# Cross attention and feed-forward layer: each transpose of probabilities as two of 64 queries, on the two row halves of the array

## The chip, the core and the metric

The kernel runs on one core of a Trainium2 chip. The core has a matrix engine (TensorE, PE in the profile, its weight loads PEld), a vector engine (VectorE, DVE), an activation engine (ScalarE, ACT), a general engine (GpSimd, POOL) and a queue for transfers (SyncE, SP). The metric is the device time of one execution in microseconds, lower is better. Before the change it is 312.67 us, the median of 3 runs (312.05 to 313.82).

## What is computed

Eight sequences of 256 rows and 256 features attend to a context of 77 rows each, with 16 heads of 64, and then go through a gated feed-forward block of width 768. Cut to what matters:

```
x = x + xattn(layernorm(x), ctx)             # x (8, 256, 256), ctx (8, 77, 256)
    xn = layernorm(x, gamma, beta); q = xn @ w_q; k, v = split(ctx @ w_kv)
    scores = (q * 64**-0.5) k^T               # per head: 256 queries x 77 keys
    attn = softmax(scores); out = (attn @ v) @ w_out + b_out, times tanh(gate)
x = x + ffn(layernorm(x))                    # silu(x wg) * (x wu), then wd
```

All inputs and the output are 32-bit.

## The kernel before

The work is one loop over the 8 sequences (rounds b = 0 to 7), after a start that loads the weights, transposes them and folds w_q with the keys. In one round the attention of sequence b is computed beside the feed-forward block of sequence b-1. The order on each engine is written out by hand in strings at the head of the file. For TensorE it is

```
PE_ORDER = "T0 S2 T1 X1T S3 V0 XT G0 G1 G2 T2 G3 S0 T3 G4 G5 V1 S1 O0 O1 D0 D1".split()
```

S0 to S3 are the scores of a unit, u = 2g + t: half the heads (g, 8 heads) by half the queries (t, 128 queries). The softmax of a unit runs on VectorE (maxima, subtraction, sums, reciprocals), ScalarE (exponentials, E0 to E3) and GpSimd (the product with the reciprocal sums, P0 to P3, line 1125), and leaves `probs[:, u, :]`: 128 queries on the partitions, 8 heads x 77 keys along them.

T0 to T3 are the stages that change (`transpose_probs`, lines 738 to 755). The product with the values needs keys on the partitions, so TensorE transposes each head's 128 x 77 block through the identity: the probabilities are the stationary operand (a weight load of 77 columns), the identity of 128 columns streams past. Eight heads make eight transposes a stage; four go to PSUM bank 4 and four to bank 5 (`ps_p` is these two banks), and each four end with one step of the semaphore `pt_done`. ScalarE (`copy_pt`, C0 to C3 in its order) waits for each step and copies that bank to `pt`, [77 keys, 8 heads, 256 queries]. There are 8 rounds x 4 stages = 32 such stages.

V0 and V1 (`values`, lines 757 to 769) multiply the values with `pt` once both query halves of a head group are copied. They write the same two banks, in 64-column halves of the array (line 767). ScalarE and VectorE take the result out as `o_hi` and `o_lo`; the step `olo_done` of VectorE frees the two banks for the next T. The other TensorE stages are X1T and XT (transposes of normalised rows, lines 790 and 781), G0 to G5 (gate and up products, line 821), O0 and O1 (output projection, lines 882 to 886), and D0 and D1 (down projection, lines 866 and 869). The start has one more form that matters here: the products at line 656 use 64 rows of the array each and alternate between its two row halves and between two banks. ScalarE's order around the copies is `C0 C1 E2 X1 O0` and later `t2 h0 C2 Tb t3 h1 C3 h2 t4 E0 h3 O1`, where t are tanh, h the rounded parts of the hidden rows and Tb a rounding copy of 1.24 us.

Of the kernel before, what the change touches and what calls it, by code (L numbers as in the profile page):

```python
# [30 lines left out]
P = 128  # L31
# [47 lines left out]
def xattn_ffn_kernel(nc, x, ctx_in, ln_gamma, ln_beta, w_q, w_kv, w_out, b_out, gate,  # L79
                     w_gate, w_up, w_down, out):  # L80
    B, S, D = x.shape
    K = ctx_in.shape[1]
# [8 lines left out]
    HG = HEADS // 2  # L91
    HB = HG // 2
# [5 lines left out]
    NU = 2 * NT  # L98
# [16 lines left out]
    with whole:  # L115
        def sem(name):
            return whole.enter_context(nc.semaphore(name))

        def sb(name, shape, dt=F32, where=whole):
            return where.enter_context(nc.sbuf_tensor(name, shape, dt))  # L120
# [9 lines left out]
        ident = sb("ident", [P, P])  # L130
# [56 lines left out]
        probs = sb("probs", [P, NU, GK])  # L187
# [6 lines left out]
        pt = sb("pt", [K, HG, Q])  # L194
# [27 lines left out]
        ps_p = ps[:, 4:6, :]  # L222
# [25 lines left out]
        scores_done, pt_done, pv_done = sem("scores_done"), sem("pt_done"), sem("pv_done")  # L248
# [4 lines left out]
        olo_done, x2lo_done, gated, hid_done = sem("olo_done"), sem("x2lo_done"), sem("gated"), sem("hid_done")  # L253
# [5 lines left out]
        exp_done, pt_copied, ohi_done = sem("exp_done"), sem("pt_copied"), sem("ohi_done")  # L259
# [32 lines left out]
        def wait(eng, s, value):  # L292

            if isinstance(value, int) and value <= 0:
                return
            eng.wait_ge(s, value)
# [53 lines left out]
        def evacuated(eng, n):  # L350

            if n in by_act:
                eng.wait_ge(s_act, by_act[n])
            if n in by_dve:
                eng.wait_ge(s_dve, by_dve[n])
# [61 lines left out]
        def v_slot(r):  # L417

            return r if r < VS else VS - 2
# [185 lines left out]
        def _(pe):  # L605
# [132 lines left out]
            def transpose_probs(b, g, t):  # L738

                u = NT * g + t  # L740
                pe.wait_ge(probs_done, NU * b + u + 1)
                if isinstance(b, int) and b == 0 and u == 0:
                    for at in (4, 5):
                        evacuated(pe, last_v - V_BANKS[::-1].index(at))
                for q in range(2):
                    m = 2 * t + q
                    if m < 2:
                        wait(pe, olo_done, NU * b + 2 * g + m - 1)
                    else:
                        pe.wait_ge(pt_copied, 8 * b + 4 * g + m - 1)  # L750
                    for h in range(HB):
                        hh = q * HB + h
                        ins = nc.tensor.transpose(ps_p[0:K, m % 2, h * P:(h + 1) * P],  # L753
                                                  probs[:, u, hh * K:(hh + 1) * K], ident[:])
                    ins.then_inc(pt_done, 1)

            def values(b, g):

# [130 lines left out]
            def stages_of(general):  # L889
                stages = {"X1T": ("ffn", transpose_x1), "XT": ("next", transpose_x)}  # L890
                for u in range(NU):
                    stages[f"S{u}"] = ("next" if u < HOISTED else "now", scores, u)
                    stages[f"T{u}"] = ("now", transpose_probs, u // NT, u % NT)
                for t in range(NT):
                    stages[f"V{t}"] = ("now", values, t)
                    stages[f"D{t}"] = ("ffn", down, t, general)
                    stages[f"O{t}"] = ("now", project, t)
                for f in range(FC):
                    stages[f"G{f}"] = ("ffn", gate_up, f, general)
                stages["job"], stages["fill"] = job, lambda name: job(stand_in[name])  # L900
                for t in range(NT):
                    stages["x" + "ab"[t]] = ("start", transpose_x1_tile, t)
                    stages["d" + "ab"[t]] = ("start", down_tile, t, general)
                    for f in range(FC):
                        stages["g" + "ab"[t] + str(f)] = ("start", gate_up_tile, t, f, general)
                stages["FL"] = ("start", transpose_largest)
                return stages
# [14 lines left out]
        def _(act):  # L922
# [41 lines left out]
            def copy_pt(b, g, t):  # L964
                for q in range(2):
                    m = 4 * g + 2 * t + q
                    act.wait_ge(pt_done, 8 * b + m + 1)
                    if t == 0 and q == 0:
                        wait(act, pv_done, NU * b + 2 * g)
                        if isinstance(b, int) and b == 0 and g == 0:  # L970
                            for row in range(RC):
                                if v_slot(row) < 2:
                                    act.wait_ge(s_vrow[row], 16)
                    nc.scalar.copy(pt[:, q * HB:(q + 1) * HB, t * P:(t + 1) * P],  # L974
                                   ps_p[0:K, m % 2, :].rearrange("k (h q) -> k h q", h=HB)).then_inc(pt_copied, 1)

            def copy_o(b, g):
                for i in range(2):
# [76 lines left out]
            for u in range(NU):  # L1055
                stages[f"E{u}"] = ("next" if u < HOISTED else "now", exponentials, u)
                stages[f"C{u}"] = ("now", copy_pt, u // NT, u % NT)
# [401 lines left out]
```

## Time and profile before

| what | value |
|---|---|
| runs | 313.82, 312.05, 312.67 us; median 312.67 |
| profiled execution | span 310.2 us from the first to the last instruction; the profile holds no time of its own beside it, so the median stands 2.5 us above the span |
| TensorE busy | 297.7 us, 96% of the span |
| VectorE, ScalarE, GpSimd busy | 76%, 55%, 54% |
| granted TensorE clock | 2.4 GHz, the higher level, throughout |
| transposes of probabilities (line 753) | 256 matmuls of 128 columns, 7.5% of the chain that ended last |

Read it so: a row of the page's fifth part or of a grouped view is one line of the kernel on one engine, with its count, busy time and mean duration. The duration of one matmul (some 273 ns for a transpose) is its latency; matmuls overlap, so what one costs in a row of many is the distance between starts, which the timeline and the chain show. The chain is the series of pieces that ended last, each released by the one before it. Its pieces are placed at the ends of instructions, the timeline at their starts, so the same stage stands some 0.17 us later in the chain.

### The profile page before, as it was taken

To read this page: it belongs to the slowest core of one execution; us is meant where nothing else is said; L and a number is where in the kernel's file an instruction comes from. 1 tells how busy PE (TensorE), PEld (TensorE's weight loads), DVE (VectorE), ACT (ScalarE), POOL (GpSimd) and SP (SyncE) were. 2 spreads that over 40 slices of the span, in tenths; PEclk is the share of its full clock that TensorE was granted. 3 is DMA by queue.
4 is the path that set the end of the run, shared out by engine and by line. 5 is a ranking of instruction groups with operands and counts; after the bars stand their busy time and mean duration, and the time that the engine had idled before them with its cause. 6 is when DMAs were issued, how large, how long until landed. Compare 5 with 4: busy or idle time off the path is not lost.

```text
span 310.2 us, 6453 instructions
## 1 busy us (share of the span) xinstructions
PE 297.7 (96%) x2399; PEld 275.6 (89%) x2399; DVE 235.3 (76%) x622; ACT 171.7 (55%) x338; POOL 166.8 (54%) x170
## 2 busy tenths in 40 slices
PE   8899999997989999999999999999999999989896
PEld 7798978786988899989898989898999889978896
DVE  1298897686789788877977787878788878785873
ACT  4365884667328724952595359427843771465142
POOL 2381763357857680966296448726770768045042
PEclk9999999999999999999999999999999999999999
DMA  7993154512522022020202020201020101200001
GB/s 190 385 367 106 37 174 173 178 51 104 162 82 72 8 71 68 0 61 20 68 2 74 1 70 2 74 34 36 2 77 34 35 3 41 68 2 0 2 1 69
DMA packets 16314, 23.29 MB, mean 75 GB/s; under 512 B 1634, under 2 KB 13898, under 8 KB 16282
## 3 DMA queue, kind: packets, MB, share of 16 engines
q1 hardware_dynamic: 16282, 22.85, 22.8%
q8 instruction: 21, 0.34, 0.5%
q14 instruction: 11, 0.09, 0.1%
HBM read 15.87 MB, written 4.62 MB: 66 GB/s over the span
## 4 chain that ended last, share of the span: by engine, by line
PE 87%; DVE 3%; POOL 3%; ACT 2%; issue 2%; DMA 1%; POOLq 0%; DVEq 0%; ACTq 0%; SPq 0%
PE ps L821 12%; PE ps L767 9%; PE ps L753 7%; PE ps L727 6%; PE ps L735 5%; PE ps L731 5%; PE ps L882 5%; PE ps L886 5%; PE ps L883 5%; PE ps L656 4%; PE ps L840 3%; PE ps L866 3%; PE ps L869 3%; PE ps L664 2%; PE ps L666 1%
## 5 line engine op out<-in xcount | busy, mean ns | idle before, releaser
L1125 POOL TENSOR_TENSOR probs<-probs,total 128x616 f32<-128x616 f32 x32 | 39.0, 1218 | 71.0 <-DVE total L1260 71.0
L974 ACT COPY pt<-ps 77x512 f32<-77x512 f32 x64 | 34.1, 583 | 48.3 <-PE ps L753 48.3
L1132 POOL TENSOR_TENSOR t_lo<-t_all,t_hi 128x1232 fp32r<-128x1232 f32 x16 | 45.6, 2850 | 4.7 <-ACT t_hi L999 4.7
L1143 POOL TENSOR_TENSOR h_lo<-hid,h_hi 128x256 fp32r<-128x256 f32 x42 | 30.9, 735 | 28.8 <-ACT h_hi L1051 28.8
L753 PE MATMUL ps<-ident,probs 128*77 128x128 f32 x256 | 33.3, 273 | 3.2 <-POOL probs L1125 2.7
L882 PE MATMUL ps<-wo_hi,o_hi 128*128 128x256 f32 x128 | 36.4, 284 | 0.0
L883 PE MATMUL ps<-wo_lo,o_hi 128*128 128x256 f32 x128 | 36.1, 282 | 0.0
L886 PE MATMUL ps<-wo_hi,o_lo 128*128 128x256 f32 x128 | 36.0, 281 | 0.0
L1243 DVE TENSOR_REDUCE top<-ps 128x4 f32<-128x308 f32 x64 | 28.7, 473 | 8.5 <-PE ps L735 8.3
L753 PEld LDWEIGHTS ps<-ident,probs 128*77 128x77 f32 x256 | 29.5, 147 | 4.1 <-POOL probs L1125 3.2
L767 PE MATMUL ps<-pt,v 77*64 77x256 f32 x256 | 31.2, 385 | 0.0
L727 PE MATMUL ps<-t_hi,xn_hi 128*128 128x308 f32 x128 | 30.7, 321 | 0.0
L987 ACT CAST o_hi<-ps 128x512 fp32r<-128x512 f32 x32 | 18.8, 586 | 21.4 <-PE ps L767 21.4
L1257 DVE TENSOR_REDUCE total<-probs 128x8 f32<-128x616 f32 x32 | 25.2, 788 | 6.5 <-ACT probs L962 6.0
L962 ACT ACTIVATE probs<-probs 128x616 f32<-128x616 f32 x32 | 22.9, 716 | 12.5 <-DVE probs L1248 12.5
L735 PE MATMUL ps<-t_hi,xn_lo 128*128 128x308 f32 x128 | 28.5, 303 | 0.0
L731 PE MATMUL ps<-t_lo,xn_hi 128*128 128x308 f32 x128 | 28.3, 302 | 0.0
L1268 DVE TENSOR_TENSOR o_lo<-ps,o_hi 128x512 fp32r<-128x512 f32 x32 | 21.3, 687 | 8.3 <-ACT o_hi L987 8.3
L1248 DVE TENSOR_TENSOR probs<-ps,top 128x308 f32<-128x308 f32 x64 | 27.3, 469 | 0.0
L1284 DVE SCALAR_TENSOR_TENSOR hid<-tanh_g,ps 128x256 f32<-128x256 f32 x42 | 17.0, 406 | 11.3 <-POOL h_lo L1143 5.9
L767 PEld LDWEIGHTS ps<-pt,v 77*64 77x64 f32 x256 | 17.0, 136 | 9.5 <-issue 1.5
L882 PEld LDWEIGHTS ps<-wo_hi,o_hi 128*128 128x128 f32 x128 | 24.0, 187 | 0.7 <-issue 0.4
(152 smaller groups left out, 817.9 us busy)
## 6 DMA issues: line engine op xcount, KB each, us to landing
v<-v_scratch SPq DMA_DIRECT2D x8, 308.0 KB
x_ln<-in_x SPq DMA_DIRECT2D x8, 256.0 KB, 4.0
v_scratch<-v_out SPq DMA_DIRECT2D x4, 512.0 KB, 2.9
stream<-in_x SPq DMA_DIRECT2D x8, 256.0 KB, 2.7
x_rooms<-in_x SPq DMA_DIRECT2D x7, 256.0 KB, 8.2
out<-stream SPq DMA_DIRECT2D x7, 256.0 KB, 2.2
wk_raw<-in_L_xattn_w_kv SPq DMA_DIRECT2D x4, 256.0 KB, 5.2
wq_raw<-in_L_xattn_w_q SPq DMA_DIRECT2D x1, 1024.0 KB, 8.1
```

What stands on the lines that cost most here:

```text
L727: mm(o, xn_hi[:, c, qs], t_hi[:, c, cols], start=c == 0, stop=False)
L731: mm(o, xn_hi[:, c, qs], t_lo[:, c, cols], start=False, stop=False)
L735: ins = mm(o, xn_lo[:, c, qs], t_hi[:, c, cols], start=False, stop=c == DC - 1)
L753: ins = nc.tensor.transpose(ps_p[0:K, m % 2, h * P:(h + 1) * P], probs[:, u, hh * K:(hh + 1) * K], ident[:])
L767: ins = mm(ps_p[e * DH:(e + 1) * DH, i, pair * Q:(pair + 1) * Q], v[:, gh * DH:(gh + 1) * DH], pt[:, h, :], start=True, stop=True)
L821: ins = mm(o[:, at:at + Q], whole(w[:, c, fs], general), whole(x2[:, c, :], general), start=x2 is x2_hi and c == 0, stop=x2 is x2_lo and c ...
L882: mm(o, o_hi[:, i, ts], wo_hi[:, i, :], start=i == 0, stop=False)
L883: mm(o, o_hi[:, i, ts], wo_lo[:, i, :], start=False, stop=False)
L886: ins = mm(o, o_lo[:, i, ts], wo_hi[:, i, :], start=False, stop=i == IC - 1)
L974: nc.scalar.copy(pt[:, q * HB:(q + 1) * HB, t * P:(t + 1) * P], ps_p[0:K, m % 2, :].rearrange("k (h q) -> k h q", h=HB)).then_inc(pt_copie ...
L1125: nc.gpsimd.tensor_tensor(p, p, total[:, u, :].unsqueeze(2).to_broadcast([P, HG, K]), ALU.mult).then_inc(probs_done, 1)
L1132: nc.gpsimd.tensor_tensor(t_lo[:, :, cols], t_all[:, :, n, cols], t_hi[:, :, cols].bitcast(F32), ALU.subtract).then_inc(tlo_done, 1)
```

## The change

Each transpose of 128 queries becomes two of 64 queries. The first takes partitions 0 to 63 of the probabilities (row half 0 of the array) and writes bank 4, the second partitions 64 to 127 (row half 1) and writes bank 5; the two alternate through the eight heads. Each bank then holds all eight heads of 64 queries instead of four heads of 128. Both steps of `pt_done` come with the last head's pair. The wait at the start of a T stage is now for both banks at once. ScalarE's two copies keep their places and their 512 elements per partition, with eight runs of 64 in `pt` instead of four runs of 128.

```
-                for q in range(2):
-                    m = 2 * t + q
-                    if m < 2:
-                        wait(pe, olo_done, NU * b + 2 * g + m - 1)
-                    else:
-                        pe.wait_ge(pt_copied, 8 * b + 4 * g + m - 1)
-                    for h in range(HB):
-                        hh = q * HB + h
-                        ins = nc.tensor.transpose(ps_p[0:K, m % 2, h * P:(h + 1) * P],
-                                                  probs[:, u, hh * K:(hh + 1) * K], ident[:])
-                    ins.then_inc(pt_done, 1)
+                if t == 0:
+                    wait(pe, olo_done, NU * b + 2 * g)
+                else:
+                    pe.wait_ge(pt_copied, 8 * b + 4 * g + 2)
+                for h in range(HG):
+                    for r in range(2):
+                        half = slice(r * P // 2, (r + 1) * P // 2)
+                        ins = nc.tensor.transpose(ps_p[0:K, r, h * P // 2:(h + 1) * P // 2],
+                                                  probs[half, u, h * K:(h + 1) * K], ident[half, half])
+                        if h == HG - 1:
+                            ins.then_inc(pt_done, 1)
...
-                    nc.scalar.copy(pt[:, q * HB:(q + 1) * HB, t * P:(t + 1) * P],
-                                   ps_p[0:K, m % 2, :].rearrange("k (h q) -> k h q", h=HB)).then_inc(pt_copied, 1)
+                    first = t * P + q * P // 2
+                    nc.scalar.copy(pt[:, :, first:first + P // 2],
+                                   ps_p[0:K, q, :].rearrange("k (h q) -> k h q", h=HG)).then_inc(pt_copied, 1)
```

On TensorE, this is stage T1 of one round and what follows it (line 753 before and line 752 after are the transposes, L735 the end of S2, L790 the stage X1T):

```order
 L735 MATMUL ps<-t_hi,xn_lo 128x308 x2
-L753 MATMUL ps<-ident,probs 77x128 [waits pt_copied,probs_done]
-L753 MATMUL ps<-ident,probs 77x128 x3
-L753 MATMUL ps<-ident,probs 77x128 [waits pt_copied]
-L753 MATMUL ps<-ident,probs 77x128 x3
+L752 MATMUL ps<-ident,probs 77x64 [waits pt_copied,probs_done]
+L752 MATMUL ps<-ident,probs 77x64 x15
 L790 MATMUL ps<-ident,x_hat 128x128 [waits x1hat_done]
```

Eight matmuls of 128 columns become sixteen of 64, and the wait in the middle moves to the front of the stage. Nothing else moves on this engine.

On ScalarE, before the change, from the copies C0 and C1 to the copy of o_hi (L962 is E2, L1021 is X1):

```order
L974 COPY pt<-ps 77x4x128 [waits pv_done,pt_done]
L974 COPY pt<-ps 77x4x128 [waits pt_done] x3
L962 ACTIVATE probs<-probs 128x616 [waits sub_done]
L1021 CAST x_hi<-ps 128x512 [waits x2t_done]
L987 CAST o_hi<-ps 128x512 [waits proj_done,pv_done]
```

and after it:

```order
L975 COPY pt<-ps 77x8x64 [waits pv_done,pt_done]
L975 COPY pt<-ps 77x8x64 [waits pt_done] x3
L962 ACTIVATE probs<-probs 128x616 [waits sub_done]
L1022 CAST x_hi<-ps 128x512 [waits x2t_done]
L988 CAST o_hi<-ps 128x512 [waits proj_done,pv_done]
```

The order and the waits are the same; only the shape of the copies is new, and the two steps that they wait for now come together.

## Rows read from the trace of the kernel before

**Rows 1.** The page: its head, busy shares of the engines, granted clock.
```profile
span 310.2 us, 6453 instructions
PE 297.7 (96%) x2399; PEld 275.6 (89%) x2399; DVE 235.3 (76%) x622; ACT 171.7 (55%) x338; POOL 166.8 (54%) x170
PEclk9999999999999999999999999999999999999999
```

**Rows 2.** Busy time in one round: us, PE, PEld, DVE, ACT, POOL, clock, DMA.
```profile
117.49:147.04 29.55, 29.55 (x242) 27.59 (x241) 23.84 (x65) 17.18 (x34) 17.23 (x14) 1.00 0.13 39
```

**Rows 3.** The chain that ended last, around T0: start us, us, what.
```profile
117.54 0.12 PE ps L869
117.66 0.87 PE ps L753 x8
118.53 0.28 PE ps L727 x2
```

**Rows 4.** Groups by form: operands, shapes, count, busy us, mean ns, idle before.
```profile
L753 PE MATMUL ps<-ident,probs 128*77 128x128 f32 x256 | 33.3, 273 | 3.2 <-POOL probs L1125 2.7 <-issue 0.5
...
L753 PEld LDWEIGHTS ps<-ident,probs 128*77 128x77 f32 x256 | 29.5, 147 | 4.1 <-POOL probs L1125 3.2 <-issue 0.9
...
L727 PEld LDWEIGHTS ps<-t_hi,xn_hi 128*128 128x128 f32 x128 | 20.3, 189 | 2.9 <-issue 2.7
...
L656 PEld LDWEIGHTS ps<-kt_hi,wqt_hi 64*128 64x128 f32 x64 | 6.3, 185 | 1.4 <-issue 1.1 <-DVE t_all L1186 0.3
...
L790 PEld LDWEIGHTS ps<-ident,x_hat 128*128 128x128 f32 x28 | 3.2, 141 | 1.3 <-DVE x_hat L1356 1.3
...
L695 PEld LDWEIGHTS ps<-ident,largest_row 128*1 128x1 f32 x1 | 0.1, 82 | 0.0
```

**Rows 5.** Timeline where row halves begin (line 656): start us, us, what.
```profile
24.97 0.30 PE L636 MATMUL ps<-ct_hi,wk_lo 128*128 128x308 f32 x1
25.20 0.19 PEld L656 LDWEIGHTS ps<-kt_hi,wqt_hi 64*128 64x128 f32 x2 [0.18 <-issue]
25.20 0.41 PE L656 MATMUL ps<-kt_hi,wqt_hi 64*128 64x308 f32 x2
...
25.45 0.31 PE L656 MATMUL ps<-kt_hi,wqt_lo 64*128 64x308 f32 x2
```

**Rows 6.** The chain: row halves (L656), and the last round's tiles (L840).
```profile
27.05 12.84 PE ps L656 x174
...
292.30 5.31 PE ps L840 x48
```

**Rows 7.** Timeline around V1 (line 767), which uses column halves.
```profile
134.45 0.40 PE L821 MATMUL ps<-x_lo,wu 128*128 128x256 f32 x2
134.78 1.95 PE L767 MATMUL ps<-pt,v 77*64 77x256 f32 x16
136.66 0.55 PE L727 MATMUL ps<-t_hi,xn_hi 128*128 128x308 f32 x2
137.04 0.44 PE L731 MATMUL ps<-t_lo,xn_hi 128*128 128x308 f32 x2
```

**Rows 8.** Timeline of TensorE, T0 to V0.
```profile
117.49 1.04 PE L753 MATMUL ps<-ident,probs 128*77 128x128 f32 x8
...
120.07 1.03 PE L753 MATMUL ps<-ident,probs 128*77 128x128 f32 x8
...
123.17 1.95 PE L767 MATMUL ps<-pt,v 77*64 77x256 f32 x16
```

**Rows 9.** Timeline of ScalarE: the copies C0, C1 and C3.
```profile
118.13 1.07 ACT L974 COPY pt<-ps 77x512 f32<-77x512 f32 x2 [4.49 <-PE ps L753]
120.70 1.06 ACT L974 COPY pt<-ps 77x512 f32<-77x512 f32 x2 [1.50 <-PE ps L753]
...
132.53 1.06 ACT L974 COPY pt<-ps 77x512 f32<-77x512 f32 x2 [0.61 <-PE ps L753]
```

**Rows 10.** Timeline: a T stage that waited for its probabilities (round 0, T3).
```profile
74.19 1.10 PE L753 MATMUL ps<-ident,probs 128*77 128x128 f32 x8 [1.77 <-POOL probs L1125]
```

## The prediction

> **What bounds the kernel now.** I read the page first: TensorE is busy for 96% of the span, the next engine for 76%, and the granted clock is at its higher level, 2.4 GHz, in every slice [rows 1]. Then the table of one round: from one T0 to the next are 29.55 us, and TensorE is busy for all of them [rows 2]. So in the steady rounds each nanosecond added to or taken from TensorE's stream moves the end, and another engine matters only if it makes TensorE wait. Third, the chain around T0: the last product of D1, 0.87 us for eight transposes, then S2, with no gap between them [rows 3]. One transpose is worth 0.87/8 = 0.109 us there, although one lasts 273 ns [rows 4]: that is latency, and it overlaps.
>
> **What a transpose is made of.** The groups by form give its two halves. The weight load of 77 columns lasts 147 ns and one of a single column 82 ns, so the array is occupied for 147 - 82 = 65 ns; the same subtraction gives 107 ns for the load of 128 rounded columns (189 ns) and 59 ns for the load of 128 columns in X1T (141 ns) [rows 4]. The load of 65 ns fits beside 0.109 us of moving columns, so the 128 moving columns set the pace now. With 64 columns the moving part is an estimated 0.109/2 = 0.055 us, less than the load, which keeps its 77 columns. So the load becomes the bound of each half.
>
> **Do two halves overlap?** The start of the program has the nearest case: line 656 works on 64 rows at a time, alternating between row halves and banks. There 174 matmuls take 12.84 us of the chain, 0.148 us a pair [rows 6], and the undisturbed step from a pair to the next in the timeline is 0.14 us, as for one full-height matmul of the same 308 columns at the rate of S2, 0.28 us for two [rows 3, 5]. The load of a half lasts 185 ns, no shorter than a full one [rows 4]; two of them one after the other would be over 0.2 us, so they ran side by side. I take the same for the transposes. Where a load alone sets the pace, at line 840, 48 matmuls take 5.31 us, 0.111 us each for loads of 107 ns [rows 6]; that adds 4 ns. My step from pair to pair is therefore 65 + 4 = 69 ns, against 109 ns for the one transpose that the pair replaces. Its bounds are 55 ns, if only the columns counted, and 109 ns, if two halves of a transpose shared what one uses now.
>
> **What entering and leaving the half mode costs.** This is the other side of the sum. At line 656 the first load in halves starts 0.23 us after the last full-height matmul where the step would have been 0.14 us: 0.09 us in which the array runs empty. Then the first matmul needs its weights, which nothing covers: the next pair starts at 25.45, 0.25 us after 25.20 and again 0.11 us more than 0.14 us [rows 5]. V1, in column halves, shows both ends: from G5's last two to V1's first is 0.33 us where two such matmuls are worth 0.24 us, 0.09 us lost at the entry; at the exit the first two of S1 take 0.38 us where the chain has 0.28 us, so 0.10 us for the uncovered load of 107 ns [rows 3, 7]. The drain at the exit I take equal to that at the entry, 0.10 us: V1's 16 matmuls take 136.66 - 134.78 = 1.88 us, room for it, but no row separates it. Now these T stages have no such cost [rows 3].
>
> The Trainium skill, "TensorEngine Tiling (Array Packing)", Key Properties, says that changing the tiling mode, unlike changing the tile, drains the engine. It gives no price; by that rule alone the change pays 64 drains and the sum could have either sign. The trace agrees, with 0.09 us at each of the two entries above.
>
> **The sum for a stage.** After the change, from the end of the previous matmul's slot to the first covered slot of the next stage: 0.09 (drain) + 0.065 (first load) + 7 x 0.069 (steps to the eighth pair) + 0.055 (its columns) + 0.10 (drain) + the next stage's first load. For T0, T2 and T3, followed by rounded operands, that load is 0.107 and the sum 0.90 us, against 0.87: +0.03. For T1, followed by X1T, the load is 0.059 and the sum 0.85: -0.02. A round gives 3 x 0.03 - 0.02 = +0.07 us, eight rounds +0.5 us. Three stages begin after TensorE stood idle (the first T0, and T3 in the first and in the last round). There the drain is over and the first load is uncovered already, as in 1.10 us instead of 1.04 [rows 8, 10], so each is 0.09 + 0.065 = 0.155 us better than summed: -0.5 us. What is left is zero. The span stays 310.2 us, and the median, 2.5 us above it, 312.7 us.
>
> **What it moves on ScalarE.** Before, the copy of bank 4 starts beside the second four transposes, 118.13 for a T0 at 117.49, and both copies take 1.06 us [rows 8, 9]. After, both banks are ready only at the end: last pair at 0.09 + 0.065 + 0.483 = 0.64 us from the stage's slot, its latency an estimated 273 - 54 = 219 ns, and the same 0.04 us to the copy as now, so at 0.90 instead of 0.64 us. The copies move by 0.26 us, to 118.39 and their end to 119.45. T1, which now waits for both at its start, stands at 120.07: 0.6 us to spare. V0 needs C1's by 123.17 and gets them at 120.70 + 0.26 + 1.06 = 122.02. V1 needs C3's by 134.78 and gets them at 132.53 + 0.26 + 1.06 = 133.85 [rows 7 to 9]. I cost this at nothing. If the cover were gone, each of the 16 stages T1 and T3 would wait for what exceeds its margin; the copies have the same 512 elements, and would each have to take half as long again before the first margin is used up. The merged wait of T0 and T2 on the freed banks is for results that are several microseconds old.
>
> **Rivals.**
> *The halves do not overlap (slower).* The place is the sixteen matmuls inside each stage. If a 32-bit transpose needs the array or its reads for itself, a pair costs at least the 109 ns of one transpose now, and 2 x 69 = 138 ns if loads and columns queue up. That is 7 x 0.040 = 0.28 us or 7 x 0.069 = 0.48 us a stage, 9 or 15.5 us in 32 stages: 322 or 328 us. It decides against the change from a pair step of about 69 + 7 ns on, where 32 x 7 x 7 ns = 1.6 us. For it speaks that no row shows a transpose in halves; against it, that line 656 overlaps in row halves and line 767, on the same 32-bit type as the transposes, in column halves. 0.13.
> *Half steps (slower).* Pair steps of 77 to 95 ns, or drains of 0.15 us around a transpose: 32 x 7 x 8 to 26 ns is 1.8 to 5.8 us, 314.5 to 318.5 us. The second load of a pair and the second end, which no row above prices, push this way. 0.15.
> *Only the columns count (faster).* Step 55 ns: 32 x 7 x 14 ns = 3.1 us less, 309.6 us; drains of 0.06 us in place of 0.09 and 0.10 give 2.2 us less. Against it stands line 840, where the load alone set the pace. 0.10.
> *No price at the switch (faster).* Then a stage is 8 x 0.069 = 0.55 us, 0.32 less: 10 us, 302 us. Both entries in the trace speak against it. 0.02.
>
> The same page of the Trainium skill, "TensorEngine Tiling (Array Packing)", Theoretical Speedup, promises up to 2x for a contraction of at most 64 rows. Halving the 0.87 us would bring 14 us; this would be the last rival in its purest form, and has no more chance than it.
>
> **How the numbers follow.** What a measurement can tell from no change is 0.5%, 1.6 us. The forecast, no change, has 0.60 and runs from 311.2 to 314.2 by itself: 3 ns on the step is 0.7 us, 0.02 us on each of the two drains 1.3 us. Faster has 0.10 + 0.02 = 0.12 and slower 0.15 + 0.13 = 0.28. The range of 310.5 to 317.5 takes in the forecast, most of the half steps and about half of the column case, and leaves out the non-overlapping halves.
>
> **What would show it.** In the profile after: transposes in pairs some 69 ns apart, with both starts of a pair close together (right), or single starts 55 ns or more apart (the first rival). The next T0 distance, 29.55 us now, should be 29.6 to 29.65 us. From the last product of D1 to the first pair should be about 0.21 us instead of 0.12, and the first weight load of S2 should start only some 0.15 us after the last pair. ScalarE's copies should start 0.26 us later with no TensorE wait named after them. A wait of T1 or a V stage for ScalarE, a lower granted clock, or a steady round off by more than 0.2 us would make the prediction wrong.

## The result and the profile after

| | runs | median | range |
|---|---|---|---|
| before | 6 | 312.06 us | 311.89 to 313.82 |
| after | 6 | 314.24 us | 311.80 to 315.18 |

The ratio is 1.0056, with an interval of 1.0031 to 1.0080: 1.7 us slower, just beyond the bound of 0.5% that the prediction set for no change, and inside its range of 310.5 to 317.5 us. The later runs show that most of this is not time of the changed transposes themselves: the granted clock fell in five of these six runs. In the comparisons below, three runs at 316.2 us and above (one each of three kernels) count as slow and are left out of the ratio, while the medians and counts have them.

The page of the changed kernel, profiled at 314.03 us (columns as in [rows 1]):

```profile
span 312.2 us, 6965 instructions
PE 298.5 (96%) x2655; PEld 269.7 (86%) x2655; DVE 235.2 (75%) x622; ACT 171.9 (55%) x338; POOL 167.1 (54%) x170
PEclk9799999999999999999999999999999999999999
```

The span is 2.0 us longer, and the third line has a digit under 9 in its second slice (7.8 to 15.6 us), long before the first changed stage.

One steady round, from T0 to T0, and the start of the program, in windows (columns of [rows 2]):

```profile
119.61:149.18 29.57, 29.57 (x273) 26.71 (x273) 23.83 (x66) 17.20 (x34) 17.27 (x14) 1.00 0.13 39
8.00:10.00 2.00, 1.38 (x11) 1.22 (x9) 0.71 (x2) 0.61 (x2) 0.11 (x1) 0.92 1.03 403
10.00:12.00 2.00, 2.00 (x9) 2.00 (x9) 0.00 (x0) 0.00 (x0) 0.00 (x0) 0.50 1.02 382
```

and the second of these windows before the change:

```profile
10.00:12.00 2.00, 2.00 (x15) 1.84 (x13) 0.80 (x1) 1.19 (x2) 0.31 (x1) 1.00 1.03 389
```

The round took 29.57 us where [rows 2] has 29.55: 0.02 us more. Between 10 and 12 us the granted clock was 0.50, the lower level of 1.2 GHz, and TensorE did 9 matmuls there instead of 15. What went before it shows in the timeline of TensorE (the bracket is its idle time and what ended it):

```profile
5.10 1.40 PE L623 MATMUL ps<-ident,ctx_raw 128*128 128x128 f32 x6
7.68 0.62 PE L623 MATMUL ps<-ident,ctx_raw 128*128 128x128 f32 x4 [1.18 <-DMA ctx_raw<-in_ctx]
...
9.38 0.38 PE L634 MATMUL ps<-ct_hi,wk_hi 128*128 128x308 f32 x1 [0.62 <-DVE ct_lo L1184]
```

and before the change:

```profile
5.10 2.39 PE L623 MATMUL ps<-ident,ctx_raw 128*128 128x128 f32 x10
...
8.44 0.39 PE L634 MATMUL ps<-ct_hi,wk_hi 128*128 128x308 f32 x1 [0.49 <-DVE ct_lo L1183]
```

In the profile after, the last rows of the context landed late, TensorE stood idle for 1.18 and 0.62 us, and soon after it ran at half the rate. None of these lines was changed.

The chain around T0 and T1 (answers to [rows 3]):

```profile
119.56 0.12 PE ps L869
119.68 0.69 PE ps L752 x16
120.38 0.48 PE ps L727 x2
120.85 0.28 PE ps L731 x2
...
122.27 0.70 PE ps L752 x16
122.97 0.59 PE ps L790 x4
```

The sixteen transposes take 0.69 us instead of 0.87, and the two matmuls behind them 0.48 instead of the plain 0.28: 1.17 against 1.15 us. The stage gains 0.18 us and the neighbour loses 0.20. T1 with its neighbour X1T takes 0.70 + 0.59 = 1.29 us; before the change it was

```profile
120.23 0.87 PE ps L753 x8
121.10 0.44 PE ps L790 x4
```

1.31 us. In the single records of the trace, the two matmuls of a pair start 3 ns apart, and behind the first pair each starts 69 ns after the one before. By form (answers to [rows 4]) and in the timeline of ScalarE (answers to [rows 9]):

```profile
L752 PE MATMUL ps<-ident,probs 64*77 64x64 f32 x512 | 24.5, 235 | 3.1 <-POOL probs L1126 2.7 <-issue 0.4
...
L752 PEld LDWEIGHTS ps<-ident,probs 64*77 64x77 f32 x512 | 20.1, 145 | 8.7 <-issue 3.8 <-POOL probs L1126 3.1
```

```profile
120.41 1.07 ACT L975 COPY pt<-ps 77x512 f32<-77x512 f32 x2 [4.78 <-PE ps L752]
123.00 1.07 ACT L975 COPY pt<-ps 77x512 f32<-77x512 f32 x2 [1.52 <-PE ps L752]
```

The loads last 145 ns, as with full height (147), and the copies start 0.80 us after their stage (119.61) instead of 0.64. The list of waits names none of TensorE for these copies.

### The profile page after: what moved, and what is told of

The parts are those of the page before. It is cut to its first block, busy times and chain, and to the rows that moved or that the text cites. A ratio compares the mean times of both kernels' runs of the same rounds, so it can differ in the third digit from the quotient of the medians.

```text
span 312.2 us, 6965 instructions
## 1 busy us (share of the span) xinstructions
PE 298.5 (96%) x2655; PEld 269.7 (86%) x2655; DVE 235.2 (75%) x622; ACT 171.9 (55%) x338; POOL 167.1 (54%) x170
## 4 chain that ended last, share of the span: by engine, by line
PE 86%; DVE 3%; DMA 3%; POOL 3%; ACT 2%; issue 2%; SPq 0%; DVEq 0%; ACTq 0%; POOLq 0%
PE ps L821 13%; PE ps L767 9%; PE ps L727 6%; PE ps L752 6%; PE ps L735 5%; PE ps L731 5%; PE ps L882 5%; PE ps L883 5%; PE ps L886 5%; PE ps L656 4%; PE ps L840 3%; PE ps L869 3%; PE ps L866 3%; PE ps L634 2%; DMA ctx_raw<-in_ctx 2%; PE ps L636 2%
## 5 line engine op out<-in xcount | busy, mean ns | idle before, releaser
L962 ACT ACTIVATE probs<-probs 128x616 f32<-128x616 f32 x32 | 23.0, 717 | 12.3 <-DVE probs L1249 12.3
L735 PE MATMUL ps<-t_hi,xn_lo 128*128 128x308 f32 x128 | 28.6, 305 | 0.0
L752 PEld LDWEIGHTS ps<-ident,probs 64*77 64x77 f32 x512 | 20.1, 145 | 8.7 <-issue 3.8
L752 PE MATMUL ps<-ident,probs 64*77 64x64 f32 x512 | 24.5, 235 | 3.1 <-POOL probs L1126 2.7
```

The source lines that it names most:

```text
L735: ins = mm(o, xn_lo[:, c, qs], t_hi[:, c, cols], start=False, stop=c == DC - 1)
L752: ins = nc.tensor.transpose(ps_p[0:K, r, h * P // 2:(h + 1) * P // 2], probs[half, u, h * K:(h + 1) * K], ident[half, half])
```

## Experiments: is the excess the change's?

Three theories. A: the start was disturbed by chance. B: the longer program (6965 instead of 6453 instructions) disturbs it. C: the transposes in halves cost more in other runs than in the profiled one, at the full clock too.

**The changed kernel again, beside the kernel before.**

> The changed kernel once more, beside the kernel before on the same chip. Theory A (a disturbed start that has nothing to do with the change): the stages cost 0.03 us a round more and nothing else, so the ratio is within 0.5% of 1, and the kernel before shows times of 313 to 315 us as often as this one. Theory B (the larger program moves the start): again about 1.5 us slower than the kernel before, in runs with a mean granted clock below 1.00; the first T stage later than 60.5 us in the profile. Theory C (the transposes in halves cost more on the chip than the profiled rounds show): slower also in runs whose mean clock is 1.00. In the profile the distance of two T0 is 29.57 us under all three.

Measured: ratio 1.001 (0.9988 to 1.0033); 12 runs, median 312.15 us, against 35 runs of the kernel before, median 311.93. Every run comes with its mean granted clock. At a clock of 1.00 the changed kernel has seven runs with median 311.97 us, the kernel before 24 with 311.92: no difference. But three of the twelve had a clock of 0.995 or 0.989, and 312.84, 314.41 and 314.69 us; of the kernel before it was one in 35 (0.995, 313.96 us). In the first comparison five of six runs of the changed kernel were of this kind, 313.05 to 315.18 us, and the sixth, at 1.00, took 311.80. C falls. What differs is how often the clock falls.

**The halves only in the branch that is not taken.** The kernel has the whole loop twice on TensorE, one for weights beyond the exact range.

```
+                if general:      # branch not taken: sixteen transposes of 64 queries
...
+                else:            # branch taken: eight of 128, as before
```

> The transposes in halves stand only in the branch that is not taken (the one for weights beyond the exact range); the branch taken and ScalarE's copies are the kernel before. The program is larger by 256 pairs of rows on TensorE, as half of the change makes it. Theory A: same as before (within 0.3%). Theory B: slower by 0.7 to 1.8 us, the mean clock below 1.00 in most runs, the distance of two T0 29.55 us as before. Theory C: same as before, all runs at clock 1.00.

Measured: 312.01 us, ratio 1.0003 (0.9991 to 1.0015), none of 11 clocks under 0.997. The larger code does nothing. This run executes the same 6453 instructions as before, so it leaves open whether the 6965 executed ones matter; two kernels of the next section settle that (6949 executed and no fall, 6469 and seven falls in 12 runs), and B falls.

**The halves only in the branch taken** (the same edit, the other way round).

> The branch taken is the changed kernel, the branch not taken has the transposes of before, so the program grows by half as much as with the change. Theory A: within 0.5% of the kernel before, steady rounds of 29.57 us. Theory B: slower by 0.7 to 1.8 us, with the clock below 1.00. Theory C: slower by 1.7 us, as much as the whole change, also at clock 1.00.

Measured: 312.88 us, ratio 1.0024 (1.0002 to 1.0046); seven of 12 runs under 0.997, down to 0.983 and 316.26 us; four at 1.00 with median 311.67. So the halves that run bring the falls. The profile of this kernel has one of them in the middle of round 0 (windows of TensorE: us, busy, clock, DMA):

```profile
72.00:74.00 2.00, 0.72 (x6) 1.00 0.00 0
74.00:76.00 2.00, 1.51 (x22) 0.89 0.55 230
76.00:82.00 6.00, 6.00 (x26) 0.50 0.26 105
82.00:84.00 2.00, 2.00 (x16) 0.90 1.02 254
```

and the timeline of TensorE just before it:

```profile
74.49 0.77 PE L765 MATMUL ps<-ident,probs 64*77 64x64 f32 x16 [1.76 <-POOL probs L1139]
75.18 0.79 PE L681 MATMUL ps<-ident,wu_raw 128*128 128x128 f32 x4
```

The clock fell right behind a T stage in halves that had waited 1.76 us: windows of 0.5 us show 1.00 up to 75.5 us and 0.57 in the next. The stage itself took the same 0.77 us as at the full clock; the four transposes after it take 0.79 us, where the profile of the changed kernel has 0.66 us behind the same stage at a clock of 1.00.

**More products in the idle stretch at the start** (7 instead of 2 products of the identity after the context's transposes).

```
-WARM_UP = (8, 2)
+WARM_UP = (8, 7)
```

> The changed kernel with 7 instead of 2 products of the identity after the context's transposes, where TensorE stood idle for about 1 us and after which the granted clock fell to 1.2 GHz for 3.4 us in the profile of the changed kernel. Theory A and B both: the clock does not fall there, all runs have clock 1.00 and stand at 311.5 to 313 us, up to 1.2 us less than the changed kernel; if the context's rows land 1.2 us later, that part of the loss stays. If the clock's fall is not due to the idle stretch, times and clocks are those of the changed kernel.

Measured: 313.05 us, ratio 1.0036 (1.0014 to 1.0059), seven of 12 under 0.997, up to 316.20 us. A miss: I expected no falls. So the idle stretch at the start is not what makes them frequent. Its profile, too, has the fall in round 0 (windows of TensorE):

```profile
72.00:74.00 2.00, 0.24 (x5) 1.00 0.00 0
74.00:76.00 2.00, 2.00 (x23) 0.65 0.83 344
76.00:78.00 2.00, 2.00 (x11) 0.50 0.13 49
78.00:80.00 2.00, 2.00 (x17) 0.99 0.00 0
```

## Experiments: where the clock falls

The profiles of the last two kernels point at T3 of round 0, the stage of [rows 10]: TensorE waits 1.77 us there for the probabilities, before the change as after it. What follows that stage, before the change:

```profile
75.12 0.60 PE L681 MATMUL ps<-ident,wu_raw 128*128 128x128 f32 x4
75.56 0.60 PE L677 MATMUL ps<-ident,wd_raw 128*128 128x128 f32 x4
```

and the stage with what follows it in the profile of the changed kernel, where the clock held here:

```profile
76.16 0.77 PE L752 MATMUL ps<-ident,probs 64*77 64x64 f32 x16 [1.77 <-POOL probs L1126]
76.86 0.66 PE L681 MATMUL ps<-ident,wu_raw 128*128 128x128 f32 x4
77.35 0.60 PE L677 MATMUL ps<-ident,wd_raw 128*128 128x128 f32 x4
```

Theory D: a stage in halves right behind this idle stretch does not hold the clock as a full-height one does. Theory E: it is all the halves together, or another place.

**All stages in halves except this one.**

```
+                if not (b == 0 and g == 1 and t == 1):   # halves, as in the change
...
+                else:                                    # T3 of round 0 as before
```

> All T stages in halves as in the changed kernel, except T3 of round 0, the one behind TensorE's longest idle stretch (about 2 us, for the probabilities), which is as before. So far 21 of 42 runs with halves in the branch taken had a mean clock under 0.997, and 1 of 46 without. Theory D (after the idle stretch the 64-row transposes count as less work for the clock than full-height ones, so the clock falls there): no or few runs under 0.997, median 311.8 to 312.2 us, ratio within 0.1% of 1. Theory E (the halves in all stages together lower it, or the other idle stretches at X1T in round 1 do): 4 to 8 of 12 runs under 0.997, median 312.5 to 313 us.

Measured: 311.96 us, ratio 1.0004 (0.9995 to 1.0013), none of 11 under 0.997. (The count on record should read 22 of 42: 5, 3, 7 and 7 in the four sets.)

**Only this stage in halves**, 31 of 32 as before.

> The kernel before, with only T3 of round 0 in halves (and its two copies). Theory D: 4 to 8 of 12 runs with a mean clock of 0.995 or 0.989 and times of 313 to 315 us, although 31 of 32 stages are as before. Theory E: as the kernel before, no or one such run, median 311.9 us.

Measured: 313.08 us, ratio 1.0036 (1.0013 to 1.0058); seven of 12 under 0.997, with 313.01 to 316.74 us, and five at 1.00 with median 311.96. One changed stage in 32 brings the falls as often as all of them. (The profile of this kernel is of an execution at 1.00, so it doesn't show the place of a fall.)

**The idle stretch filled, with the change and without.**

```
+                if b == 0 and u == 3:
+                    pe.wait_ge(pt_copied, 8 * b + 4 * g + 2)
+                    for _ in range(8):
+                        mm(ps_p[:, 1, 0:P], ident[:], ident[:], start=True, stop=True)
                 pe.wait_ge(probs_done, NU * b + u + 1)
```

> The changed kernel with eight products of the identity (sixteen rows of 109 ns, 1.7 us in all) in the idle stretch ahead of T3 in round 0. Their result is overwritten. Theory D, and any by which that idle stretch lets the clock fall: all runs at clock 0.999 or 1.00, median 311.8 to 312.2 us. Theory E: clocks and times as in the changed kernel, a quarter to a half of the runs under 0.997.

> The kernel before with the same filling. Its clock hardly ever fell, so under each theory it stays within 0.1% of the kernel before, 311.8 to 312.0 us; 0.2 us more if the filling ends later than the probabilities are ready.

Measured: 312.18 us with the change (1.0010, 1.0001 to 1.0019), none of 11 under 0.997; 312.16 us without (1.0015, 1.0001 to 1.0029), one of 12. The filling costs some 0.2 us in both (without the change I had expected at most 0.1%, or this 0.2 us if the filling outlasts the wait), and with it none of the changed kernel's runs fell. D holds: the clock fell in half of the runs (29 of 54) where this stage was in halves behind the idle stretch, and in one of 45 in the four kernels that keep the stage at full height (the first of this section and the one with the halves in the branch not taken) or fill the stretch. The kernel before, in the three sets of runs whose clocks are on record, fell in 3 of 87.

Three limits. The place of a fall was seen in three profiles only: two behind this stage, and the first one at the start of the program. Halves behind a shorter idle stretch, 0.92 us ahead of T3 in the last round, stayed in the first kernel of this section, and none of its 11 runs fell; but the widened loads below, which also keep this T3 at full height, fell in 3 of 12, so this stage need not be the only place. And a stage in halves differs from a full-height one in rows, in columns and in length (0.77 against 1.10 us); no run tells which of these matters to the clock.

## Experiments: what the stages cost

**One half after the other**, no alternation.

```
-                for h in range(HG):
-                    for r in range(2):
+                for r in range(2):
+                    for h in range(HG):
```

> The changed kernel with the order of the sixteen transposes of a stage turned round: first all eight of row half 0, then all eight of row half 1, so neighbours share a half and a bank. If the step of 69 ns holds because the two halves load and stream side by side, each transpose now takes a step of its own: 65 ns of load + 4, 16 x 0.069 = 1.10 us a stage from first to last pair instead of 0.54, a round of about 29.57 + 4 x 0.5 = 31.6 us, the span near 327 us. If the alternation did nothing (the array takes them as they come), the stage stays at 0.54 us and the span at 310 to 312 us.

Measured (one run, clock 1.00): 321.14 us, span 319.2. The chain and the window of one round:

```profile
119.17 1.02 PE ps L752 x16
120.19 0.48 PE ps L727 x2
```

```profile
119.10:149.99 30.89, 30.89 (x273) 1.00 0.12 37
```

The stage takes 1.02 instead of 0.69 us, and the round 1.32 us more. So the alternation does bring overlap. I expected 0.5 us a stage and got 0.33, because the two halves still overlap in part. The timeline in three windows of 0.05 us, from 119.35, 119.60 and 119.85, shows how many matmuls of a T0 are in flight there: four with the first half alone, seven with both, five with the second alone.

```profile
119.10 0.48 PE L752 MATMUL ps<-ident,probs 64*77 64x64 f32 x4
119.42 0.44 PE L752 MATMUL ps<-ident,probs 64*77 64x64 f32 x7
119.63 0.49 PE L752 MATMUL ps<-ident,probs 64*77 64x64 f32 x5
```

By the single records, the first half's eight matmuls start from 119.10 to 119.63 us and the second half's from 119.43 to 119.96. Each half, alone or beside the other, steps by 69 ns (its first step, with the uncovered load, is 0.12 us); the second runs 0.33 us behind the first. The Trainium skill, "TensorE: Matmul & The Clock Gate", Part 3, says that a weight load is pulled ahead of matmuls in flight only where the row group differs. The trace agrees that it happens where the group differs: the second half's first load starts at 119.43 us, with three matmuls of the first half still to start.

**One pair of halves more, ahead of each full-height stage.**

```
+                for r in range(2):
+                    half = slice(r * P // 2, (r + 1) * P // 2)
+                    nc.tensor.transpose(ps_p[0:K, r, 0:P // 2], probs[half, u, 0:K], ident[half, half])
```

> The kernel before with one pair of 64-query transposes ahead of the eight full-height ones of each T stage, overwritten by them, and the wait for both banks at the front. This is the price of the mode change with next to no work in it. By the prediction: 0.09 (drain) + 0.065 (first load) + 0.055 (columns) + 0.10 (drain) + 0.065 (the next load of 77 columns) = 0.375 us a stage, a round of 29.55 + 4 x 0.375 = 31.05 us. If the drain is only on the way in, 0.28 us a stage and 30.65 us; if there is no price, 0.07 us and 29.8 us.

Measured (one run, clock 1.00): 323.21 us, span 321.4; one round, the chain at its T0, and the timeline there:

```profile
120.49:151.53 31.03, 31.03 (x249) 1.00 0.12 37
```

```profile
120.45 0.12 PE ps L872
120.56 0.21 PE ps L751 x2
120.78 1.03 PE ps L756 x8
```

```profile
120.29 0.28 PE L872 MATMUL ps<-wd,h_lo 128*128 128x256 f32 x1
120.49 0.28 PE L751 MATMUL ps<-ident,probs 64*77 64x64 f32 x2
120.70 1.10 PE L756 MATMUL ps<-ident,probs 128*77 128x128 f32 x8
```

(31.03 - 29.55)/4 = 0.37 us a stage, against 0.375 expected, where a drain on the way in alone would give 0.28: both ends cost. The pair starts 0.20 us after the last full-height matmul, where that step is 0.12 us in [rows 3], and the eight 0.21 us after the pair, which leaves 0.09 us for the drain on the way out beside a load and the columns of the pair. How the sum splits into its single terms is not measured further.

**Loads of 128 columns instead of 77** for seven of the eight heads, on the kernel with T3 of round 0 at full height. The surplus columns are read by nobody.

```
-                            ins = nc.tensor.transpose(ps_p[0:K, r, h * P // 2:(h + 1) * P // 2],
-                                                      probs[half, u, h * K:(h + 1) * K], ident[half, half])
+                            n = K if h == HG - 1 else P
+                            ins = nc.tensor.transpose(ps_p[0:n, r, h * P // 2:(h + 1) * P // 2],
+                                                      probs[half, u, h * K:h * K + n], ident[half, half])
```

> All T stages in halves except T3 of round 0, and for seven of the eight heads the weight load takes 128 columns of the probabilities instead of the head's 77; the surplus columns end in partitions 77 to 127 of the two banks, which nothing reads. In the kernel before, a load of 128 columns of 32-bit operands lasted 141 ns against 147 ns for 77, so 59 instead of 65 ns of the array. If the load sets the step from pair to pair, the step falls from 69 to about 63 ns, a stage by 0.04 us, a round by 0.15 us to 29.42 us, and the time by 1.2 us, ratio 0.996. If something else sets the 69 ns (the number of instructions, the columns), nothing moves: 29.57 us a round and ratio 1.00.

Measured: 310.95 us against 312.07 (12 and 17 runs), ratio 0.9973 (0.9950 to 0.9996). At a clock of 1.00 the medians are 310.87 (nine runs) and 311.94 us. Loads by form, one round, and the chain at T0 (one record of the sixteen is missing):

```profile
L754 PEld LDWEIGHTS ps<-ident,probs 64*128 64x128 f32 x434 | 15.9, 138 | 6.7 <-issue 3.7 <-POOL probs L1144 1.2
```

```profile
117.63:147.03 29.40, 29.40 (x273) 1.00 0.13 39
```

```profile
117.70 0.65 PE ps L754 x15
118.35 0.48 PE ps L727 x2
```

The load of more columns lasts 138 instead of 145 ns, the stage 0.65 instead of 0.69 us and the round 29.40 instead of 29.57. The columns that stream are still 64, so the load did set the step of 69 ns, and at a clock of 1.00 this version beats both kernels by 1.1 us. Three of its 12 runs, and two of the 17 of the kernel before in that comparison, had a clock of 0.994 or 0.995; where it fell in these is open, as the profile kept of each kernel is of an execution at 1.00.

## Why the prediction was right, and where it was not

- **The pair step of 69 ns** was right. The pairs start 69 ns apart and the stage of sixteen took 0.69 us in the chain. Turning the order left the step of each half at 69 ns, and widening the loads lowered it, as a load-bound step would go.
- **Drain and uncovered load at both ends** were right in sum: 0.37 against 0.375 us in the experiment made for it. The exit drain, taken from the entry with no row of its own, held; that was a guess that came true.
- **The sum.** A round was to cost 0.07 us more and cost 0.02 (29.57 against 29.55). T0 came as forecast to 0.01 us (1.17 against 1.15, forecast +0.03), and so did T1 (1.29 against 1.31, forecast -0.02); the rest is in T2 and T3, also followed by rounded operands, at +0.01 and +0.02 instead of +0.03 each by the starts of their matmuls. At an undisturbed clock the two kernels are equal within 0.1 us, 311.97 and 311.92: the forecast of no change, for the work itself. The 312.7 us of the forecast stood too high by 0.6 us for another reason: it added to the span 2.5 us, the distance of the median of three runs (312.67) from the span of one of them. In every run on record the time is 1.7 to 2.0 us above the span of that same run.
- **ScalarE.** The copies came 0.16 us later against their stage, not 0.26, because their stage itself starts 0.09 us late, which my sum counted in the distance and the timeline does not. No wait followed, as said.
- **What failed** is what the prediction made of the stages behind an idle stretch: "there the drain is over and the first load is uncovered already, so each is 0.155 us better than summed". As a term of the sum it held: from T3 of round 0 to the start of L677, 74.19 to 75.56 us before the change and 76.16 to 77.35 us after it, are 1.37 and 1.19 us, 0.18 us less, as 0.155 and the 0.02 of a stage with an uncovered 32-bit load behind it make. But it took such a stage for nothing but a gain, and read the row of full granted clock in [rows 1] as a condition that would stay. Behind the 1.77 us of [rows 10], a T3 in halves let the clock fall to 1.2 GHz in about half of the runs, at about 1.2 us for a mean clock of 0.995 (313.1 against 312.0 us in the kernel with that stage alone) and 2.8 us for 0.989 (314.7). That is a mechanism that the prediction lacked, not a term mis-sized: a lower clock stood among its own signs of being wrong, and no rival had it.
- **What was luck.** The measured median, 314.24 us, lies above the 314.2 us up to which the forecast was to run by itself. Only the wider range held it, drawn to take in most of the half steps and about half of the column case. Neither happened, so it is luck that the range took in what the clock did.
- **The profiled run's own 2.0 us** come from the fall at 10 to 12 us and from the late rows of the context (1.18 us idle), in unchanged code; T3 of round 0 starts at 76.16 us instead of 74.19, so all of it lies ahead of that stage. That this one instance is chance is argued, from its place ahead of every changed stage and from the later profile of the same kernel, in which the context's rows are late too (1.43 us idle) and the clock stays at 1.00 (span 310.5 us); it was not isolated.

## What to carry to other kernels

Splitting matmuls over row halves pays when the time per pair falls by more than the entry and exit cost: here 8 x 0.04 us saved against about 0.37 us less one pair's own work, so about zero. Loads that are shorter tip it, as measured; a longer run of halves should too, which no run here tried. Before changing what TensorE does, look for its idle stretches in the timeline: the stage right behind one of 1.77 us decided here whether the clock stayed up, and one stage in 32 was enough to move the median by 1.1 us. When a median moves and a steady round does not, compare runs by their mean clock before believing either.

## What the runs showed of the hardware that was not expected

- A 32-bit weight load of 128 columns is shorter than one of 77, in halves as at full height: 138 against 145 ns here, 141 against 147 in [rows 4].
- The granted clock is not the same in every run of one program. With a changed T3 of round 0 it fell in 29 of 54 runs, down to a mean of 0.983, and times went up to 316.74 us; the kernel before, with the same 1.77 us of idle time ahead of full-height transposes, fell in 3 of 87.
- Two row halves whose transposes are issued one half after the other still overlap: the second half's first matmul started 0.33 us after the first half's, while three of the first half's eight were still to start.
